# Order of the down products, split halves of the last one, and the queue of the last two stores in a transformer layer on eight cores

**Profile.** How to read it: one execution, slowest core, us unless ns; L and a number is a source line. 1 busy time by engine, 2 the same in 40 slices (tenths; PEclk the granted TensorE clock), 3 DMA queues, 4 the chain that set the end, 5 groups by cost and what they waited for, 6 DMA issues and landing times.

```text
span 1522.2 us, 26128 instructions; the slowest of 8 cores (1510.9 to 1522.2 us)
## 1 busy us (share of the span) xinstructions
PE 1459.5 (96%) x10636; PEld 987.7 (65%) x10636; DVE 724.7 (48%) x1041; ACT 339.5 (22%) x450; POOL 91.9 (6%) x174
## 2 busy tenths in 40 slices
PE   4899999979999999999999999999899999999995
PEld 2454444436666767788844888844788845888742
DVE  6874223324444333366632556622556613675613
ACT  3663011121111111122210223201223211232300
POOL 0121000000000000000002100002000002000001
PEclk9788899999999999999999999999999999999998
DMA  7644567654476675955587755589655579644443
GB/s 210 209 152 140 121 148 162 162 117 113 130 198 157 150 192 157 281 158 153 152 249 225 231 151 149 151 249 242 202 150 153 156 244 267 203 149 150 151 140 105
DMA packets 85176, 265.55 MB, mean 174 GB/s; under 512 B 9537, under 2 KB 17985, under 8 KB 81730
## 3 DMA queue, kind: packets, MB, share of 16 engines
q1 hardware_dynamic: 69282, 190.48, 42.1%
q0 software_dynamic: 15776, 73.41, 19.1%
HBM read 218.24 MB, written 64.49 MB: 186 GB/s over the span
## 4 chain that ended last, share of the span: by engine, by line
PE 86%; DMA 6%; DVE 3%; issue 2%; ACT 1%; POOL 1%; DVEq 0%; POOLq 0%; SPq 0%; ACTq 0%
PE ps L226 84%; DMA sx<-x 6%; PE ps L342 1%; PE ps L660 1%; DVE fh L220 1%; DVE d_s L220 1%; DMA xt<-x 0%; POOL out L89 0%; POOL sx L89 0%; DVE d_g L220 0%; DVE s_fp L220 0%; DVE st L302 0%; DVE wo_lo L223 0%; DVE st L303 0%; ACT xnsc L330 0%
## 5 line engine op out<-in xcount | busy, mean ns | idle before, releaser
L226 PE MATMUL ps<-xs,ring 128*128 128x256 f16 x5376 | 590.0, 273 | 8.5 <-DVE d_s L220 6.4
L226 PEld LDWEIGHTS ps<-xs,ring 128*128 128x128 f16 x5376 | 526.4, 98 | 72.4 <-issue 10.0
L226 PE MATMUL ps<-ring,hA_hi 128*128 128x512 f16 x672 | 254.7, 379 | 0.0
L226 PE MATMUL ps<-ring,hA_lo 128*128 128x512 f16 x672 | 254.7, 379 | 0.0
L226 PEld LDWEIGHTS ps<-ring,hA_lo 128*128 128x128 f16 x672 | 65.8, 98 | 78.9
L226 PEld LDWEIGHTS ps<-ring,hA_hi 128*128 128x128 f16 x672 | 65.8, 98 | 78.8
L226 PE MATMUL ps<-xnT_hi,wqh 128*128 128x512 f16 x256 | 100.6, 393 | 0.0
L226 PE MATMUL ps<-xnT_lo,wqh 128*128 128x512 f16 x256 | 100.6, 393 | 0.0
L226 PE MATMUL ps<-xnT_hi,wql 128*128 128x512 f16 x256 | 100.5, 393 | 0.0
L226 PE MATMUL ps<-pT_hi,v_hi 128*128 128x128 f16 x544 | 92.4, 220 | 6.1 <-DVE invr L726 6.1
L220 DVE TENSOR_TENSOR hA_lo<-fh,hA_hi 128x1536 f16<-128x1536 f32 (+1 forms) x48 | 95.1, 2016 | 1.8 <-ACT hA_hi L215 1.8
(11 more groups left out here) (119 smaller groups left out, 1500.2 us busy)
## 6 DMA issues: line engine op xcount, KB each, us to landing
ring<-wst_scr SPq DMA_DIRECT2D x252, 512.0 KB, 4.1
pb<-wprep POOLq DMA_DIRECT2D x18, 1024.0 KB, 10.4
wst_scr<-tb SPq DMA_DIRECT2D x72, 256.0 KB, 5.1
xs<-xs_scr POOLq DMA_DIRECT2D x8, 1792.0 KB, 17.6
wst_scr<-pb SPq DMA_DIRECT2D x54, 256.0 KB, 3.1
xt<-x SPq DMA_DIRECT2D x16, 512.0 KB, 6.5
xs_scr<-s_sp POOLq DMA_DIRECT2D x16, 512.0 KB, 5.2
sscr<-stl SPq DMA_DIRECT2D x16, 512.0 KB, 2.7
```

Source lines behind the costliest of these rows:

```text
L226: return k.op("te", lambda e: e.matmul(out, lhsT, rhs, start=start, stop=stop, skip_group_check=shared), inc=inc)
```

**Timings so far.**

- time, median of 3 runs: 1738.79 us (1524.05 to 1742.38; the three are 1742.38, 1524.05, 1738.79)
- profiled execution: its time: 1523.7 us
- profiled execution: its span on the slowest core (core 6): 1522.2 us
- spans of cores 0 to 7: 1510.9, 1515.7, 1519.2, 1514.5, 1521.3, 1518.5, 1522.2, 1518.4 us
- busy share of the span: PE, DVE, ACT, POOL: 96%, 48%, 22%, 6%
- chain that ended last, by engine: PE 86%, DMA 6%, DVE 3%, issue 2%, ACT 1%, POOL 1%
- on that chain, the largest line besides the matmuls: DMA sx<-x 6%

**Computes.**

```python
xn = layernorm(x)
q, k, v = split(xn @ w_qkv.T)                      # 512 wide each
s = softmax(causal(q @ k.T / sqrt(512))) @ v @ w_out.T + b_out
h = silu(xn @ (w_gate/127).T) * (xn @ (w_up/127).T)  # 3072 wide
g = silu(h @ (w_down/127).T)
out = x + s * g
```

**Patch.** It has four parts, and leaves the work of each matmul as it is.

1. The order of the down products is 1 6 5 7 3 4 2 in place of 1 6 5 2 7 3 4. The stored order of the down weights and the list all_blk follow it. Product 2, which is accumulated in the banks of product 1, is now the last of each token block.
2. In the products 7, 3, 4 and 2, both tiles' sums and silus are written before the first of the two `finish_block` calls; before, tile 0 was finished ahead of tile 1's sum. Each tile has its own signal from TensorE.
3. In the last product of the last token block, all the matmuls of tile 0 come first and then all of tile 1 (`split`). The ring groups are given free behind tile 1's matmuls.
4. The last two tiles are stored from the SP queue, with semaphores dE0 and dE1, in place of the GpSimd queue.

```diff
-DOWN_STEPS = [1, 6, 5, 2, 7, 3, 4]
+DOWN_STEPS = [1, 6, 5, 7, 3, 4, 2]
...
-        for (ha, hb) in ((0, 0), (1, 1), (0, 1), (1, 0)):
+        for (ha, hb) in ((1, 1), (0, 1), (1, 0), (0, 0)):
...
-        k.wait("gp", t)
-        o_tok[n] = k.dma("gp", o_q[ti, hb], buf, f"dO{n % 8}")
+        eng = "sy" if n >= len(all_blk) - 2 else "gp"
+        k.wait(eng, t)
+        o_tok[n] = k.dma(eng, o_q[ti, hb], buf, f"dE{n % 2}" if eng == "sy" else f"dO{n % 8}")
         sx_load(n + 2)
...
+            split = tb == NTB - 1 and idx == len(DOWN_STEPS) - 1
+            ts = [None, None]
+            first_slot = slot_no[0]
+            slot_no[0] += NCELL
+            for js in ((0,), (1,)) if split else ((0, 1),):
+                for u in range(NCELL):
+                    n, s = divmod(first_slot + u, 2)
+                    k.wait("te", ring_tok[n], *(free[banks[j]] for j in js), h_ready[(u, "a" if c < 3 else "s")])
+                    for hp in range(2):
+                        w = ring[n % RING][:, s, hp * 512:(hp + 1) * 512]
+                        for j in js:
+                            for hl in range(2):
+                                first = fresh and u == 0 and hp == 0 and hl == 0
+                                fin = u == NCELL - 1 and hp == 1 and hl == 1
+                                last = hl == 1 and hp == 1
+                                ts[j] = mm(bank(banks[j]), hA[hl][:, c, 2 * u + hp, j * 128:(j + 1) * 128], w,
+                                           first, fin, inc=last, shared=True)
+                    if s == 1 and js[-1] == 1:
+                        ring_use[n] = ts[1]
+                        ring_load(n + RING)
...
                     k.wait("se", t, d_busy.get(("g", j)))
                     free[banks[j]] = x = silu(d_g[j], b, SC)
-                    d_busy["g", j] = finish_block(d_g[j], x)
+                    done.append((d_g[j], x))
...
-                    free[banks[j]] = x = tt(buf, b, buf if pr != 4 else d_s1[j], ALU.add)
+                    free[banks[j]] = x = tt(buf, b, buf, ALU.add)
                     k.wait("se", x)
-                    x = silu(buf, buf, SC)
-                    tk["o", pr, j] = finish_block(buf, x)
+                    done.append((buf, silu(buf, buf, SC)))
+            for j, (buf, x) in enumerate(done):
+                tk["o", pr, j] = finish_block(buf, x)
+                if pr == 2:
+                    d_busy["g", j] = tk["o", pr, j]
```

More of the change, by code:

```diff
@@ L205, in build_program @@
     sems = (["pe", "ve", "se", "gp", "dC", "dC2", "dX0", "dX1", "dX2", "dX3", "dWq0", "dWq1", "dWv0", "dWv1", "dWo", "dS0", "dS1",
-             "dP0", "dP1", "dQ0", "dQ1", "dZ0", "dZ1", "dXS", "dL0", "dL1"]
+             "dP0", "dP1", "dQ0", "dQ1", "dZ0", "dZ1", "dXS", "dE0", "dE1", "dL0", "dL1"]
             + [f"dO{i}" for i in range(8)]
@@ new lines, in down @@
+            ts = [None, None]
[17 more added lines that the diff above has]
+                        ring_load(n + RING)
+                    if idx == 0 and u in tail:
+                        for fn in tail[u]:
+                            fn()
@@ L957, in down @@
+            done = []
             for j in range(2):
                 b = bank(banks[j])
+                t = ts[j]
                 if pr == 1:
```

**Forecast.** TensorE is busy 96% of the span, leaving only stalls between token blocks and the time after the last matmul. 1523.7 - 10.0 + 0.5 + 1.2 = 1515.4, say 1515; own range 1510 to 1519, 80% range 1506 to 1522.

**After the run.** New time over old: 0.9949, so faster.

The changed kernel takes 1513.1 us in the median of ten runs, the kernel before 1524.49 in ten; the ratio is 0.9949 with a 95% interval of 0.9935 to 0.9964, a gain of some 7.8 us. That is inside 2%, as forecast, and on the side forecast (1515). The ratio leaves out executions in which one die of the chip ran at a lower clock, and two of the three runs shown ahead of the prediction (1738.79 and 1742.38) were such.

The account below looks back on a forecast made before the run.

Parts of the forecast that it names:

- The tail: What follows the last matmul to the span's end: 16.1 us before, 6.1 predicted, a gain of 10.0.
- The finish behind the last matmul: Tile 31's silu, multiply and add alone remain after the last matmul: 2.3 us instead of 6.15.
- SP's landing: At the kernel's end, the last store issued by SP lands 3.1 to 3.4 us after the add.
- GpSimd's last load: Tile 31's sx load, issued 6.1 us after product 4; with the 9.2 drain, SP decides the end by about 1.
- The drain rival: GpSimd's closing drain ends a fixed time after the last landing, wherever issued; gain only 3.9, time 1521.5; chance 0.15.
- The boundaries: TensorE's stalls between token blocks, 8.5 us in all; the new product order was to change them by +0.5.
- the d_s wait: TensorE's wait after product 4 for VectorE's sum behind that product, 4.14 us at worst; predicted to go.
- the sum +1.7: Time added between token blocks: +0.5 for stalls with product 4 ahead of product 2, +1.2 for lower clock.
- a sign of being wrong: TensorE's waits on g_s, the sum emptying bank 2 at block starts, vanishing or exceeding 7 us.
- The clock term: At the first boundary, one 3.9 us stall instead of two brings the lower clock: +1.2 us (0 to 2.4).
- Loads come in time: Rival: sx loads arrive in time and the stalls between token blocks go; time 1504; chance 0.12.
- The slower case: Rival: late sx loads, landing in 14.0, hold VectorE at each block boundary; time 1529; chance 0.10.

Follow-up runs that it names:

- experiment 1: The kernel before with one edit: the last two tiles stored from the SP queue; ratio to before 0.9954.
- experiment 2: The changed kernel with its last two stores back on the GpSimd queue; ratio to before 0.9959.
- experiment 9: The changed kernel run once more without any edit, beside shorter weight rings; ratio to before 0.9934.
- experiment 5: The changed kernel with the old order of the down products (1 6 5 2 7 3 4), all else kept; ratio to before 0.9936.
- experiment 3: The changed kernel without the split of the last product's halves; ratio to before 0.9943.
- experiment 4: The changed kernel with four sx buffers instead of two and a weight ring of 9 groups instead of 11; 1504.9 us, ratio to before 0.9888.
- experiment 6: The changed kernel with the old order of the down products, four sx buffers and a weight ring of 9 groups; ratio to before 0.9908.
- experiment 12: The kernel before with four sx buffers and a weight ring of 9 groups alone; ratio to before 0.9947.
- experiment 8: The changed kernel with the finishes of product 2's two tiles moved behind the next block's first sums on VectorE; ratio to before 0.9907.

**Why the prediction was right.**

**The tail** carried the forecast: 10.0 us predicted, 10.2 measured, and each of its steps held. The finish behind the last matmul: 2.3 predicted; 1507.64 - 1505.25 = 2.4. SP's landing: 3.1 to 3.4 predicted; SyncE had seen it 3.2 behind the add. GpSimd's last load is issued before the last matmul's end and its drain ends 0.8 ahead of SP, about 1 predicted. The drain's row is longer, 9.21 us before, 9.48 behind a load here, and up to 9.94 on core 4:

```profile
L1015 POOLq DRAIN  x1: 9943/9943/9943, 1495.1 to 1495.1; - x1
```

But behind a load the row starts 0.4 us ahead of the load's own issue, on core 6:

```profile
1500.90 0.55 POOL L89 DMA_DIRECT2D sx<-x  x1
```

Counted from the start of that issue the drain ends 9.1 us later, as it did behind the store before (9.2), and 9.5 on core 4, where VectorE had to wait for that load.

The drain rival fell twice: in the changed kernel the drain ends before the last landing, and experiments 1 and 2 move it by moving GpSimd's own last DMA. By the Trainium skill (DMA: Bandwidth & Descriptors, Issuing engines are not separate DMA queues) issuing from several engines saves only the sequencer's time. For the transfer itself that agrees: from the last add to SyncE's drain it took 3.5 us before and 3.2 in experiment 1. But experiment 1 took 6.5 us off the tail, because GpSimd's closing drain no longer stood behind the store, and of that the section says nothing. The Trainium skill's 12 ns (VectorE: DVE Perf Modes, The DRAIN you can't avoid) is for the drains that the runtime puts around a kernel; the prediction took it for the program's closing drains. Of the drains at line 1015, the program's own, only SyncE's 7 ns is near it; in the changed kernel ScalarE's took 0.6 us, VectorE's 0.7, TensorE's 4.1, and GpSimd's 9.0 to 11.1 us in all the runs.

**The boundaries** were right in kind. I expected the d_s wait to be replaced by a g_s wait of about the same size, and that is what came: d_s to zero, g_s 5.7 us. But in the profiled execution the sum +1.7 (0.5 + 1.2) came out at -2.2. By boundary: 3.9 us of stall predicted, 4.81 measured; 5.1 and 0.87; about 0 and 0. The step that failed there carried the old loads over with a shift of 0.8 us: the last finish of the second boundary began 10.4 us behind its product (1075.99 - 1065.57), not 15.

Landings differ that much between executions: the changed kernel's g_s waits summed over the cores to 22.5 us in one profile and 34.1 in the other (experiment 9), and on the slowest core to 5.7 and 8.5, the second above the 7 us that I had named as a sign of being wrong. One trace does not give such a stall to better than some 3 us, and -2.2 is one execution's number. The ratios give a gain of 7.8 us, and in experiment 9 of 10.1; with 10.2 us from the tail, that leaves +2.4 and +0.1 us for the boundaries, each uncertain by 2 to 3 us. The +1.7 of the prediction lies between the two, so the total came out near the forecast; but that is partly luck, since the parts, boundary by boundary, were off.

**The clock term** was +1.2 and came out at +1.1, by luck, for both of its parts were mis-sized. I took the loss at the second boundary of the kernel before as 1.2 us, from three us of it. Its row says 1.7: 43 matmuls in 6.42 us, which at 0.111 us each (112 in 12.39) take 4.8. In the changed kernel that loss is gone, which I had not expected, and the first boundary lost 2.8 us and not 1.2: 87 matmuls in 12.40 us, 9.6 at the full pace. There the granted clock over 849 to 863 us was 0.88 on four cores and 0.76 on core 6; in the kernel before it was 1.00 there on all eight, with the stall in two pieces. The length of a stall alone did not decide: one of 2.2 to 4.8 us was followed by the lower level on five cores and one of 1.8 (core 2) was not, but in the kernel before one of 1.9 (core 2, second boundary) was, and one of 2.5 (core 7) was not.

**The rivals.** "Loads come in time" did not happen with two buffers, and its 1504 is just what four buffers give (1504.9). The slower case did not come: no landing of 14 us on the slowest core. Of the four parts of the change, the SP stores gave 6.5 of the 10.2 us of tail, the new order 1.0 (experiment 5), the split 0.9 (experiment 3), and the sums ahead of the finishes the rest, some 1.8, by difference and not by a run of their own. These sums also removed the d_s waits; the new order gave nothing at the boundaries that these runs can show.

**What to carry to other kernels.**

Look at what each engine does after its last real instruction: a queue whose closing drain is long must get its last DMA early, and here moving two stores was worth about as much as removing every stall (0.0046 and 0.0053). When one wait is to be removed, find what is late next before counting the gain; the second wait was already in the trace. An in-order engine that waits for a load should do first what others need from it, or the load should be asked for a round earlier: either took the stalls to zero, without fewer bytes.

**What the runs showed of the hardware that I had not expected.**

GpSimd's closing drain ended 9.0 to 9.2 us behind the start of the issue of its own last DMA, on all cores of the kernels in which that DMA is a store (before, experiments 2, 4, 6 and 12), and 9.0 to 10.6 us behind where it is a load (the others), the most where that load was latest (experiment 8, cores 0 and 7). Its rows are 9.05 to 9.21 us long behind a store and 9.25 to 11.08 behind a load. In the kernel before, the last landing came 6.3 us ahead of the drain's end. What the drain does in that time no run here shows.

With four buffers the median landing of an sx load was 8.8 to 10.5 us by core, with two 6.4 to 6.7, while the slowest core's span became 7.6 us shorter (1511.1 to 1503.5): how long a load takes says nothing until it is set against when it is needed.
